# Numerator and denominators earlier in each attention group, and a rearranged passage from attention to the feed-forward rows

## The diff under test

In each group the numerator is copied out of `ps_num` at tile 6 instead of tile 13, and the denominators are made at tile 10 and read at tile 11; own scores and denominators swap their banks (`ps_max[1]` and `ps_max[2]`), and the waits go with them. The last group's denominators are no longer made from GpSimd's sums but by 64 matmuls straight from the 16 tiles of `p_f`, right behind the last value matmuls. In the passage, all four blocks of attention rows and of the residual for batch 0 are loaded ahead, into buffers of their own (`apart` lies where `w1_lo` is written later); 8 instead of 12 of the wide weights are split before the rows, in other places, and the rest after; the splits of the attention rows stand at tiles 0 to 3, and the output projections at tiles 7, 9, 11, 13 instead of 8, 10, 12, 14 of the last group.

```diff
--- before.py
+++ after.py
@@ -137,6 +137,10 @@
         wo_hi = sb2("wo_hi", [P, C, D], F32R)
         wo_lo = sb2("wo_lo", [P, C, D], F32R)
         w1_hi = sb2("w1_hi", [P, C, HID], F32R)
+        passing = two.enter_context(ExitStack())
+        passing.enter_context(nc.sbuf_tensor("under_apart", [P, C - 1, HID], F32))
+        apart = passing.enter_context(nc.sbuf_tensor("apart", [P, C, S], F32))
+        passing.close()
         w1_lo = sb2("w1_lo", [P, C, HID], F32R)
         a_raw = sb2("a_raw", [P, 2, S])
         x_raw = sb2("x_raw", [P, S])
@@ -281,15 +285,15 @@
 
 
         WIDE = C + C * HID // S
-        EARLY = 3 * C
+        EARLY = 2 * C
         wide_at = {at: (n,) for n, at in enumerate(
-            ((2, 0), (2, 1), (2, 2), (2, 3), (2, 5), (2, 7), (2, 10), (2, 12), (2, 14), (3, 0), (3, 2), (3, 4)))}
-        wide_row = {1 + n: EARLY + n for n in range(WIDE - EARLY)}
+            ((2, 2), (2, 4), (2, 6), (2, 8), (2, 14), (2, 15), (3, 8), (3, 9)))}
+        wide_row = {0: (EARLY + 2, EARLY + 3)} | {m: (EARLY + 3 + m,) for m in range(1, WIDE - EARLY - 3)}
         w2_row = {0: 2, 1: 3, 2: 4, 3: 5, 9: 6, 10: 7}
         first_y_at = {(3, 10): 0, (3, 12): 1, (3, 14): 2}
-        attended_at = {(3, 2 * c + 1): (c,) for c in range(C)}
-        turn_x_at = {(3, 4): 0, (3, 7): 1, (3, 10): 2, (3, 13): 3}
-        out_project_at = {(3, 8): 0, (3, 10): 1, (3, 12): 2, (3, 14): 3}
+        attended_at = {(3, c): (c,) for c in range(C)}
+        turn_x_at = {(3, 4): 0, (3, 5): 1, (3, 6): 2, (3, 7): 3}
+        out_project_at = {(3, 7): 0, (3, 9): 1, (3, 11): 2, (3, 13): 3}
 
         def wide_source(n):
             if n < C:
@@ -343,8 +347,8 @@
             run(B - 1, False, True)
 
         m_s = ps_max[0][:, P:2 * P]
-        ps_own = ps_max[1][:, 0:P]
-        ps_den = ps_max[2][:, 0:P]
+        ps_own = ps_max[2][:, 0:P]
+        ps_den = ps_max[1][:, 0:P]
         ps_den_end = ps_score[0][:, 0:P]
         ps_hid = (ps_num, ps_max[2])
         first_x = tuple(turned[:, c] for c in range(C))
@@ -355,6 +359,8 @@
 
         first_o = ps_proj + ps_max[0:2]
         ps_out = ps_score + ps_max[0:2]
+        first_a = (a_raw[:, 0], a_raw[:, 1], x_t[:, :], apart[:, 0])
+        first_r = (x_raw[:, :], apart[:, 1], apart[:, 2], apart[:, 3])
         end_whole = (a_raw[:, 0], a_raw[:, 1], x_raw[:, :], x_t[:, :])
 
         @block.sync
@@ -443,10 +449,21 @@
                 wait(sp, sum_z_made, C * (b - 1))
                 sp.dma_start(a_raw[:, c % 2], attn_dram[bass.ds(b, 1), c].rearrange("o p s -> (o p) s")).then_inc(a_landed[c % 2], DMA)
 
-            def attended_apart():
-
-                sp.wait_ge(a_landed[0], DMA)
-                sp.dma_start(x_t[:, :], attn_dram[0, 2]).then_inc(a_landed[0], DMA)
+            def first_attended():
+
+                for j in range(HG):
+                    sp.wait_ge(stacked[1][j], stack_count(B - 1, C - 1))
+                for r in range(2):
+                    sp.wait_ge(attn_stored[r], 2 * DMA)
+                sp.wait_ge(v2_mm, C * B)
+                for c in range(C):
+                    sp.dma_start(first_a[c], attn_dram[0, c]).then_inc(a_landed[c % 2], DMA)
+
+            def first_residual(c):
+
+                for q in range(P // QUAD):
+                    sp.dma_start(first_r[c][QUAD * q:QUAD * (q + 1), :].rearrange("p (tb f) -> p tb f", f=QUAD),
+                                 blocks(x, 0, c, q)).then_inc(x_landed, DMA)
 
             def residual(b, c):
                 wait(sp, x_made, C * b + c)
@@ -493,8 +510,10 @@
                         for n in range(4):
                             wide(n)
                     if last and g == 2:
-                        for n in range(4, 9):
-                            wide(n)
+                        first_attended()
+                        for c in range(C):
+                            wide(C + c)
+                            first_residual(c)
                     bound = not (last and g == C - 1)
                     if more:
                         stack_pair(*after(b, g, 2), 0)
@@ -505,24 +524,8 @@
                         wide_late(EARLY)
                         wide_late(EARLY + 1)
                         wide_late(EARLY + 2)
-                        attended(0, 3)
-                        residual(0, 1)
-                        residual(0, 2)
-                        residual(0, 3)
                     if more:
                         stack_pair(*after(b, g, 2), 1)
-                    if last and g == 2:
-                        for n in range(9, EARLY):
-                            wide(n)
-
-                        for j in range(HG):
-                            sp.wait_ge(stacked[1][j], stack_count(b, 3))
-                        for r in range(2):
-                            sp.wait_ge(attn_stored[r], 2 * DMA)
-                        attended(0, 0)
-                        attended(0, 1)
-                        residual(0, 0)
-                        attended_apart()
                     if bound:
                         own_weights(*after(b, g, 1))
                     if not (first and g < 2):
@@ -576,29 +579,33 @@
 
             sp.wait_ge(ids_landed, DMA)
             sp.wait_ge(av_mm, C * C * B)
-            sp.wait_ge(sum_made, sums_of(C * B - 1, 1, HG - 1))
+            sp.wait_ge(den_mm, C * B)
             expert_weights(0, 0)
             w2_piece(0)
             w2_piece(1)
+            wide_late(EARLY + 3)
             expert_bias(0)
             w2_piece(2)
+            wide_late(EARLY + 4)
             expert_weights(0, 1)
             store_over_den()
             w2_piece(3)
             last_over_den()
             store(B - 1, C - 2)
             store(B - 1, C - 1)
+            wide_late(EARLY + 5)
             expert_weights(0, 2)
             for n in range(4, 6):
                 w2_piece(n)
-                wide_late(EARLY + n - 1)
+                wide_late(EARLY + n + 2)
             for r in range(2):
                 sp.wait_ge(attn_stored[r], DMA * C * B // 2)
             attended(1, 0)
             attended(1, 1)
             w2_piece(6)
+            wide_late(WIDE - 4)
+            w2_piece(7)
             wide_late(WIDE - 3)
-            w2_piece(7)
 
             def rows(b, first, last):
                 if not first:
@@ -699,16 +706,13 @@
                         for j in range(C):
                             in_low(b + 1, j)
                     own_value(b, g)
-                    for n in range(SUMS // 2):
+                    for n in range(SUMS // 2 if not (last and g == C - 1) else 0):
                         if n == 4 and g == 1 and not last:
                             for j in range(C, 2 * C):
                                 in_low(b + 1, j)
                         add_probabilities(b, g, n)
 
             batches(pool, batch)
-            for n in range(SUMS // 2, SUMS):
-                add_probabilities(B - 1, C - 1, n)
-
             def add_residual(b, c):
 
                 pool.wait_ge(z_made, C * b + c + 1)
@@ -818,9 +822,9 @@
                 act.copy(wide_parts(n)[0], wide_buffer(n)).then_inc(wide_hi_made, 1)
 
             def attended_high(b, c, first=False):
-                act.wait_ge(a_landed[c % 2], DMA * (2 * b + c // 2 + 1))
+                act.wait_ge(a_landed[c % 2], DMA * 2 if first else DMA * (2 * b + c // 2 + 1))
                 wait(act, o_mm, C * b)
-                a = x_t[:, :] if (first and c == 2) else a_raw[:, c % 2]
+                a = first_a[c] if first else a_raw[:, c % 2]
                 act.activation(a_hi[:, c], a, ACT.Identity, bias=bv_col[:, c:c + 1]).then_inc(a_hi_made, 1)
 
             weights_high(1)
@@ -886,8 +890,6 @@
             def w2_high(n):
                 act.wait_ge(w2_landed[n % 2], DMA * (n // 2 + 1))
                 if n == 0:
-                    act.wait_ge(sum_made, sums_of(C * B - 1, 2, HG - 1))
-                if n == 2:
                     act.wait_ge(den_mm, C * B)
                 act.copy(w2_hi[:, 2 * n:2 * n + 2], w2_raw[:, n % 2]).then_inc(w2_hi_made, 1)
 
@@ -937,10 +939,11 @@
             y_high(0, C - 1, first_x[C - 1])
             expert_high(0, 0, True)
             w2_high(0)
-            act.wait_ge(sum_made, sums_of(C * B - 1, 2, 1))
             hidden(0, 0)
             hidden(0, 1)
             w2_high(1)
+            wide_high(EARLY)
+            wide_high(EARLY + 1)
 
             def rows(b, first, last):
                 for m in range(KH):
@@ -955,8 +958,8 @@
                         expert_high(b, 1 if m == 0 else 2, True)
                     if m == (6 if first else 4):
                         expert_high(b, 3)
-                    if first and m in wide_row:
-                        wide_high(wide_row[m])
+                    for n in wide_row.get(m, ()) if first else ():
+                        wide_high(n)
                     if not last and m in (6, 10, 14):
                         expert_high(b + 1, m // 4 - 1)
```

(51 more changed lines are left out.)

## The program it belongs to

```python
query = seq2 + b_self
key = jnp.concatenate([seq1 + b_prev, seq2 + b_self], 1)
value = jnp.concatenate([seq1, seq2], 1)
# q, k, v: projections with Wq, Wk, Wv, split into 16 heads of 32
score_prev = einsum('bhqd,bhkd->bhqk', q, k[:, :, :l1]) * SCALE      # masked to seq_len1
score_self = (q * k[:, :, l1:]).sum(-1, keepdims=True) * SCALE       # one own key per query
weights = softmax(concatenate([score_prev, score_self], -1))
attn = einsum('bhqk,bhkd->bhqd', weights[..., :-1], v[:, :, :l1]) + weights[..., -1:] * v[:, :, l1:]
x = x + attn @ Wo + bo
h = gelu(x @ W1 + b1)                                                # 512 -> 2048
x = x + concatenate([h @ W2 + b2, h @ We[indices] + be[indices]], -1)  # 384 shared, 128 of the expert
```

## The kernel as it stood

| | before |
|---|---|
| median of 3 runs | 1755.53 us (1751.35 to 1756.41) |
| profiled execution, its own time | 1752.24 us |
| its span | 1750.0 us |
| TensorE busy | 1688.4 us (96%) |
| VectorE busy | 861.4 us (49%) |
| ScalarE busy | 700.0 us (40%) |
| GpSimd busy | 662.2 us (38%) |
| mean granted clock of TensorE | 0.985 |

### Profiler output for the unedited kernel

How to read it: one execution, slowest core, us unless ns; L and a number is a source line. 1 busy time by engine, 2 the same in 40 slices (tenths; PEclk the granted TensorE clock), 3 DMA queues, 4 the chain that set the end, 5 groups by cost and what they waited for, 6 DMA issues and landing times.

```text
span 1750.0 us, 29595 instructions
## 1 busy us (share of the span) xinstructions
PE 1688.4 (96%) x9024; PEld 1289.4 (74%) x9024; DVE 861.4 (49%) x1370; ACT 700.0 (40%) x1223; POOL 662.2 (38%) x518
## 2 busy tenths in 40 slices
PE   5999999999999999999986999999999999999998
PEld 5766767667676676766744788888888888888886
DVE  4576675765757657577575433232323323232322
ACT  3354454544545445454454433233232323233321
POOL 3267594875948759577566001010000101010000
PEclk8999999999999999999988999999999999999999
DMA  6454544645446455463434423232231414132211
GB/s 139 85 123 100 117 116 90 138 99 114 110 95 135 98 115 110 99 133 93 110 104 129 146 66 75 65 55 73 45 86 45 87 48 86 54 61 79 37 25 24
DMA packets 392175, 157.90 MB, mean 90 GB/s; under 512 B 291666, under 2 KB 352082, under 8 KB 392098
## 3 DMA queue, kind: packets, MB, share of 16 engines
q1 hardware_dynamic: 360326, 144.00, 36.9%
q10 hardware_dynamic: 31772, 13.05, 2.9%
HBM read 77.75 MB, written 28.34 MB: 61 GB/s over the span
## 4 chain that ended last, share of the span: by engine, by line
PE 86%; DVE 6%; issue 4%; DMA 1%; SPq 1%; ACT 0%; DVEq 0%; POOL 0%; ACTq 0%
PE ps_proj L1382 17%; PE ps_max L1334 7%; PE ps_max L1335 7%; PE ps_max L1336 7%; PE ps_max L1423 7%; PE ps_num L1463 7%; PE ps_score L1450 6%; PE ps_proj L1404 5%; PE ps_num L1334 3%; PE ps_score L1334 3%; PE ps_score L1336 3%; PE ps_num L1335 3%; PE ps_score L1335 3%; PE ps_num L1336 3%; PE ps_max L1477 2%
## 5 line engine op out<-in xcount | busy, mean ns | idle before, releaser
L1034 DVE TENSOR_REDUCE m_col<-ps_max 128x1 f32<-128x512 f32 x512 | 333.6, 686 | 264.8 <-PE ps_max L1423 262.9
L809 ACT ACTIVATE p_f<-ps_score 128x512 f32<-128x512 f32 x512 | 303.3, 601 | 375.6 <-PE ps_score L1450 290.7
L674 POOL TENSOR_TENSOR p_sum<-p_sum,p_f 128x512 f32<-128x512 f32 x256 | 326.7, 1307 | 1.0 <-ACT p_f L809 1.0
L1237 DVE TENSOR_TENSOR h_lo<-h_f,h_hi 128x512 fp32r<-128x512 f32 x128 | 88.0, 688 | 409.8 <-ACT h_hi L915 409.7
L716 POOL TENSOR_TENSOR z_f<-z_f,a_raw 128x512 f32<-128x512 f32 x28 | 35.8, 1290 | 667.7 <-ACT z_f L924 646.4
L671 POOL TENSOR_TENSOR p_sum<-p_f 128x512 f32<-128x512 f32 x128 | 175.6, 1393 | 232.8 <-PE ps_max L1477 231.7
L1382 PE MATMUL ps_proj<-in_hi,w_hi 128*128 128x512 f32 x512 | 205.1, 401 | 14.4 <-POOL in_lo L679 7.2
L1450 PE MATMUL ps_score<-stacks 99*128 99x512 f32 x512 | 213.9, 419 | 4.6 <-ACT p_f L809 4.6
L1382 PE MATMUL ps_proj<-in_hi,w_lo 128*128 128x512 f32 x512 | 203.8, 398 | 0.0
L1382 PE MATMUL ps_proj<-in_lo,w_hi 128*128 128x512 f32 x512 | 203.5, 398 | 0.0
L1423 PE MATMUL ps_max<-stacks 97*128 97x512 f32 x512 | 182.8, 405 | 4.5 <-DVE m_col L1034 3.7
(11 more groups left out here) (141 smaller groups left out, 3013.6 us busy)
## 6 DMA issues: line engine op xcount, KB each, us to landing
stacks<-parts SPq DMA_DIRECT2D x384, 128.0 KB, 2.4
raw<-in_x_dram SPq DMA_DIRECT2D x128, 64.0 KB, 2.5
raw<-in_fside_BxSxS_dram SPq DMA_DIRECT2D x128, 64.0 KB, 2.7
spread<-own_scratch SPq DMA_DIRECT2D x128, 64.0 KB, 2.8
attn_scratch<-num SPq DMA_DIRECT2D x32, 256.0 KB, 3.0
x_raw<-in_x_dram SPq DMA_DIRECT2D x128, 64.0 KB, 2.2
we_raw<-in_L_cond_We_dram SPq DMA_DIRECT2D x32, 256.0 KB, 2.9
spread<-den_scratch ACTq DMA_DIRECT2D x124, 64.0 KB, 2.8
```

Source lines behind the costliest of these rows:

```text
L674: pool.tensor_tensor(p_sum[:, j], p_sum[:, j], p_f[:, i], ALU.add).then_inc(sum_made, 1)
L809: act.activation(p_f[:, i], ps_score[i % 2][:, :], ACT.Exp, scale=SCALE).then_inc(p_made, 1)
L1034: dve.tensor_reduce(m_col[:, n % C, n // C:n // C + 1], ps_max[n % 3][:, :], AX.X, ALU.max).then_inc(max_made, 1)
L1237: dve.tensor_tensor(h_lo[:, m % 2], h_f[:, :], f(h_hi[:, m % 2]), ALU.subtract).then_inc(h_lo_made, 1)
```

## Timing with the edit

The edit hardly moved the run time (-0.22%).

| | before | after |
|---|---|---|
| median | 1751.78 us (16 runs, 1750.33 to 1756.41) | 1747.85 us (16 runs, 1746.41 to 1750.27) |
| ratio, 95% interval | | 0.9978 [0.9970, 0.9986] |
| span of the profiled execution | 1750.0 us | 1745.8 us |
| TensorE busy | 1688.4 us | 1694.9 us |
| GpSimd busy | 662.2 us | 644.7 us |

A forecast was written before the change was run, and what follows sets the result against it. TensorE was taken as nearly always busy in the attention batches, idle 6.7 of 44 and 13.6 of 43 us in the passage. 5.6 + 8 + 2 + 2 - 1.5 = 16 us; 14 off 1755.5 gave 1741.5 us (1733 to 1751).

The forecast's parts named there:

- The numerator's waits go, 5.6 us: Value matmuls no longer wait for the numerator's copy: 5.6 us in 16 waits over the kernel, 1.4 us in the passage.
- The denominators one tile earlier cost nothing if GpSimd is in time: Attention groups: each group's denominators come one tile earlier, which GpSimd just meets; no cost was put in the sum.
- 8 us for the attention rows: First output projection: four buffers filled a group ahead remove the 6.3 us wait, ScalarE work shrinks a little; about 8 us.
- 2 us for fewer splits: Four weight splits leave the groups where the maxima wait 3.7 us for VectorE; about 2 us gained.
- 2 us of clock: Passage from last attention groups to the rows: smaller gaps, so less of it on the lower clock; about 2 us.
- the 1.5 us cost of the last denominators: Last group: 64 matmuls for 16 add about 3.2 us, half falling into the 2.9 us numerator wait; net 1.5 us.
- strongest way to the other side: Denominators wait for GpSimd, some 0.5 us in each of 32; late splits delay first rows 6 us; end 1762; slower 0.08.
- likeliest case: Whole kernel: the change is faster, chance 0.82, with 1741.5 us expected, between 1733 and 1751.

## Looking back

### Why the prediction was wrong

The forecast was 1741.5 us (1733 to 1751), 14 us under the 1755.5 us of the first three runs. Measured on 16 runs each, the change gives 3.9 us on 1751.8 us. The time lies in the range only by luck: the range hung on a base that was itself 3.7 us high, and on a base of 1751.8 it would have ended at 1747.3. The gain was overrated by more than three times.

**The main cause: the change makes two blocks of narrow matmuls out of one in each attention group, and a block costs 0.34 us beside its work.** Moving the denominators one tile ahead parted them from the own scores and the turned maxima, with a large score matmul and four projection matmuls between. With the denominators put back behind tile 11, in front of the other two, and all else of the change kept, the kernel took 1739.9 us instead of 1747.9, a ratio of 0.9931 [0.9910, 0.9952] to the kernel before where the whole change has 0.9978 [0.9970, 0.9986], and each group was 0.34 us shorter. The same step was measured without the new passage: with the numerator alone moved, the stretch of a group in which the denominators stand (score tile 10 to 12) takes 3.64 us, and with the denominators one tile earlier as well it takes 3.98 us, as in the whole change. In the trace, two full-width matmuls start 0.23 us apart, and the step into a 32-column block is 0.33 us. The narrow ones start in fours, 0.11 us from four to four; the step out of the block is 0.22 us, and the next one, between two large matmuls, is 0.34 us. That adds up to about 0.34 us a block. The Trainium skill (TensorEngine Tiling (Array Packing), Key Properties) says that a change of the tiling mode drains TensorE, and the trace agrees as far as it goes: the steps grow at both edges of the block. What TensorE does in that time it does not show, and blocks of another width or length were not tried.

Step by step:

- *The numerator's waits go, 5.6 us.* The mechanism was right and its size in the plain groups was put too small: the step across the value matmuls shrank by 0.26 us a group in the mean (4.15 to 3.89 us), and with the numerator alone moved the kernel took 1746.7 us, ratio 0.9963 [0.9952, 0.9975]. The forecast counted the 16 waits that are listed; in the kernel before that step was 4.05 to 4.29 us, so a loss stood in every group. The last two groups took part of the gain back, 2.8 and 1.2 us, as TensorE waited 6.9 us there for the maxima.
- *The denominators one tile earlier cost nothing if GpSimd is in time.* This is the step that failed. GpSimd was in time (no wait for its sums shows up), but the move itself was not free: 0.34 us a group, which is 8 us by the medians. In the traces the kernel with the denominators put back is 10.3 us ahead by the last two groups, but its last group but one is 1.7 us longer, with a wait of 5.5 us for the maxima instead of 4.1. The two moves together, without the new passage, gave 1753.5 us, a ratio of 1.0005 [0.9993, 1.0018]. The gain that was forecast as 5.6 us was zero.
- *The passage: 8 us for the attention rows, 2 us for fewer splits, 2 us of clock, and the 1.5 us cost of the last denominators.* The sum came out, but not by its terms, so part of it is luck. The last two groups got 2.8 and 6.4 us shorter and the stretch from the last value matmuls to the first output block 3.4 us, 12.6 us together, where these terms and the 1.4 us of the numerator in the passage make 11.9. The wait for the attention rows fell from 6.3 to 0.9 us, 5.4 us of the 8. The 2 us for fewer splits failed: TensorE's wait for the maxima became 4.3 us for 3.7, 4.1 us of it while one split on VectorE took 4.21 us, where most take 0.67, beside a run of GpSimd. The last denominators cost less than the 1.5 us. The 64 matmuls take 3.7 us, but the 2.9 us wait for the last numerator, which stood in their place, is gone, and so are the sixteen that stood further on (1.1 us). The lines show it, first the kernel before, then the changed one:

```profile
950.53 3.64 PE L1463 MATMUL ps_num<-p_f,v_st 128*32 128x512 f32 x32
957.06 0.47 PE L1334 MATMUL ps_num<-y_hi,w_hi 128*128 128x512 f32 x1 [2.89 <-DVE num L1072]
...
944.82 3.64 PE L1469 MATMUL ps_num<-p_f,v_st 128*32 128x512 f32 x32
948.28 3.68 PE L1493 MATMUL ps_score<-p_f,ones 128*32 128x128 f32 x128
952.17 0.47 PE L1340 MATMUL ps_num<-y_hi,w_hi 128*128 128x512 f32 x1 [0.21 <-issue]
```

From the start of the last value matmuls to the first hidden block it is 7.35 us for 6.53, so 0.8 us more, and 1.1 us less behind it. What the higher clock gave was not measured by itself; from the last value matmuls to the first output block the granted clock was 0.83 over 20.5 us before and 1.00 over 17.1 us after.

- *What was left out: the four splits taken out of the passage are due in the first row steps.* The prediction had them only as its strongest way to the other side, 6 us. They came in its likeliest case: from the first to the fifth output block the changed kernel takes 33.0 us for 28.2, with a new wait of 7.9 us for the low parts of the first layer's weights. With VectorE's product of the last numerator moved behind those splits, the wait became one of 4.4 and one of 3.8 us and the time stayed at 1747.9 us. With the denominators' way through HBM made early it was still 6.6 us, though that stretch took 30.4 us for 33.0. In both, ScalarE stood 5 to 9 us for weights of the second layer ahead of the casts that were wanted. So neither VectorE's product nor that trip alone holds these steps. The traces show one thing more: the load queue itself stands, until VectorE has split a weight and so freed its buffer, 8.8 us at a time in the changed kernel, 8.9 with the product moved and 6.0 with the early trip:

```profile
SPq L445 <- DVE w_lo L1095: 11.6, 4, 8.8
```

In the changed kernel it issues nothing from 954.6 to 963.4 us, for the first late split comes at 962.7 us. Loads thus wait for splits and splits for loads. That this order of casts, splits and loads makes the 4.8 us is argued and not shown: a kernel with another order, with one more buffer, or with the four splits back in the passage was not tried.

- *The strongest way to the other side* had also the denominators waiting for GpSimd. That did not happen. The cost that did come has nearly its size, 0.34 us a group for 0.5, from another source.

The sum of what was missed: the groups were forecast 4.2 us shorter and came 2.5 us longer, 6.7 us; the first output blocks came 4.8 us longer. That is 11.5 us; the head of the kernel adds 0.9 us, which is chance as far as can be seen (in the profiled executions of all eight kernels the first value matmuls start between 93.9 and 95.7 us, and at 94.8 and 95.7 in two that differ only in the passage), and the passage returned 0.7 us more. 16 less 11.5 less 0.9 plus 0.7 is 4.3 us, the spans' difference of 4.2.

### What to carry to other kernels

Before moving a small matmul by one slot, look whether it leaves a block of its own kind: its price is the number of changes between full-width and narrow matmuls times the step at their edges, and this is read from the starts of neighbours, since a busy engine shows no idle time there. A wait that vanishes from the list of waits is a gain only where the start of the next stage moves; compare stage starts of both kernels. Work taken out of a crowded stage is due somewhere, so ask first when its consumer runs and which engine's order it joins.

### What the runs showed of the hardware

- A change between 128-column and 32-column matmuls costs TensorE about 0.34 us for going in and coming out, at the clock level of 2.4 GHz (granted 1.00), and no idle time is printed for it: TensorE's busy time rose from 172.65 to 173.62 us in a window of 175 us while the groups got no shorter.
- The 16 denominators with the 8 matmuls of the own scores and the turned maxima, as one block, take 1.45 us from the first start to the next score tile (601.82 to 603.27). As two blocks, the same matmuls take 1.01 and 0.58 us (603.06 to 604.07, 605.42 to 606.00), and two entries of 0.32 to 0.33 us and two exits of 0.34 us instead of one each.
- A subtraction on VectorE whose like takes 0.67 us took 4.2 to 7.3 us in the seven kernels with the earlier copy of the numerator, while GpSimd worked without a break, and it ended 0.55 us behind the end of GpSimd's run each time. The kernel before has no such long one.
